# Dimension-first order of the query and key channels in a decoder layer's cross-attention

## The diff under test

The host orders the columns of the query and key weights dimension first (all heads of dimension 0, then of dimension 1, ...). The parts in DRAM are ordered sequence first, `[part, sequence, channel, token]`. So one packed row (16 heads of 256 tokens, or of 120 positions) is one piece of DRAM: 8192 or 3840 bytes, where it was 16 pieces of 512 or 240 bytes. `load_rows` puts all rows that use the same query part into one transfer (a part is read 3, 2 or 1 times), and the key parts 0 to `copies` - 1 beside it: 7 transfers for a sequence, where it was 13. The stores are now one for each chunk of 128 channels; their pieces in DRAM are 512 bytes for queries (before: 1024) and 240 bytes for keys (before: 1920). The three rows of maxima go in one transfer, where it was three.

```diff
@@ prepare_pass, SyncE
-                        sp.dma_start(dram["k_parts"][part].rearrange("(c p) s -> p c s", p=P)[:, :, some],
-                                     k_parts[:, part, :, some]).then_inc(s["stored"], 16)
+                        for c in range(CC):
+                            sp.dma_start(dram["k_parts"][part, seqs, c * P:(c + 1) * P, :].rearrange("b p s -> p b s"),
+                                         k_parts[:, part, c, some].rearrange("p (b s) -> p b s", s=S2)).then_inc(s["stored"], 16)
@@ load_rows
-    for r, (of_q, of_k) in enumerate(TERMS):
-        rows = slice(r * HD, (r + 1) * HD)
-        sp.dma_start(q_pack[rows, :, :], dram["q_parts"][of_q].rearrange("(h d) t -> d h t", d=HD)
-                     [:, :, bass.ds(b * T, T)]).then_inc(came, 16)
-        sp.dma_start(k_pack[rows, :, :], dram["k_parts"][of_k].rearrange("(h d) s -> d h s", d=HD)
-                     [:, :, bass.ds(b * S2, S2)]).then_inc(came, 16)
+    first = 0
+    for part in range(PARTS):
+        copies = PARTS - part
+        rows = slice(first * HD, (first + copies) * HD)
+        sp.dma_start(q_pack[rows, :, :], dram["q_parts"][part, b].rearrange("(o d h) t -> o d (h t)", o=1, d=HD)
+                     .to_broadcast([copies, HD, H * T])).then_inc(came, 16)
+        sp.dma_start(k_pack[rows, :, :], dram["k_parts"][0:copies, b].rearrange("r (d h) s -> r d (h s)", d=HD)).then_inc(came, 16)
+        first += copies
@@ project_pass, SyncE
-                        sp.dma_start(dram["q_parts"][part].rearrange("(c p) t -> p c t", p=P)[:, :, bass.ds(g * GN, GN)],
-                                     q_parts[i][:, part]).then_inc(s[f"out{i}"], 16)
+                        for c in range(CC):
+                            sp.dma_start(dram["q_parts"][part, g * GB:(g + 1) * GB, c * P:(c + 1) * P, :].rearrange("b p t -> p b t"),
+                                         q_parts[i][:, part, c, :].rearrange("p (b t) -> p b t", b=GB)).then_inc(s[f"out{i}"], 16)
@@ attention_pass, SyncE
-                    for part in range(PARTS):
-                        sp.dma_start(q_pack[b % SLOTTED][Q_ROWS + part:Q_ROWS + part + 1, :, :],
-                                     top_t[part * H:(part + 1) * H, :]).then_inc(s["top_in"], 16)
+                    sp.dma_start(q_pack[b % SLOTTED][Q_ROWS:Q_ROWS + PARTS, :, :], top_t[:]).then_inc(s["top_in"], 16)
@@ build
-    dram["q_parts"] = nc.dram_tensor("q_parts", [PARTS, C, N], BF16, kind="Internal").ap()
-    dram["k_parts"] = nc.dram_tensor("k_parts", [PARTS, C, B * S2], BF16, kind="Internal").ap()
+    dram["q_parts"] = nc.dram_tensor("q_parts", [PARTS, B, C, T], BF16, kind="Internal").ap()
+    dram["k_parts"] = nc.dram_tensor("k_parts", [PARTS, B, C, S2], BF16, kind="Internal").ap()
@@ layout, on the host
+    def by_dimension(w):
+        return np.ascontiguousarray(w.T.reshape(C, H, HD).transpose(0, 2, 1).reshape(C, C))
-        "Wq": np.ascontiguousarray(a["L0_xattn_Wq"].T),
-        "xWk": np.ascontiguousarray(a["L0_xattn_Wk"].T),
+        "Wq": by_dimension(a["L0_xattn_Wq"]),
+        "xWk": by_dimension(a["L0_xattn_Wk"]),
```

More of the change, by code:

```diff
@@ L241, in _ @@
                         sp.wait_ge(s[ready], done)
-                        sp.dma_start(dram["k_parts"][part].rearrange("(c p) s -> p c s", p=P)[:, :, some],
-                                     k_parts[:, part, :, some]).then_inc(s["stored"], 16)
+                        for c in range(CC):
+                            sp.dma_start(dram["k_parts"][part, seqs, c * P:(c + 1) * P, :].rearrange("b p s -> p b s"),
+                                         k_parts[:, part, c, some].rearrange("p (b s) -> p b s", s=S2)).then_inc(s["stored"], 16)
                 sp.wait_ge(s["w_o1_in"], 16)
-                sp.wait_ge(s["stored"], 16 * (1 + STORES * (1 + PARTS)))
+                sp.wait_ge(s["stored"], 16 * (1 + STORES * (1 + PARTS * CC)))
             @block.gpsimd
@@ L899 @@
 X_LEVELS, W_LEVELS = 32767.0, 127.0
-LOADED = 16 * (2 * len(TERMS) + 1)
+LOADED = 16 * (2 * PARTS + 1)
 SLOTTED = 5
@@ L970, in _ @@
                     if g == 1:
-                        sp.wait_ge(s["out0"], 16 * PARTS)
+                        sp.wait_ge(s["out0"], 16 * PARTS * CC)
                         sp.wait_ge(s["ones"], 2 * SLOTTED)
@@ L976, in _ @@
                     if g == 3:
-                        sp.wait_ge(s["out1"], 16 * PARTS)
+                        sp.wait_ge(s["out1"], 16 * PARTS * CC)
                         load_rows(sp, dram, q_pack[2], k_pack[2], 2, s["rows_in"])
@@ L980, in _ @@
                         load_rows(sp, dram, q_pack[3], k_pack[3], 3, s["rows_in"])
-                sp.wait_ge(s["out0"], 16 * PARTS * G // 2)
+                sp.wait_ge(s["out0"], 16 * PARTS * CC * G // 2)
                 sp.wait_ge(s["rows_in"], LOADED_BEFORE * LOADED)
                 sp.wait_ge(s["attention_in"], 2 * 16)
-                sp.wait_ge(s["out1"], 16 * PARTS * G // 2)
+                sp.wait_ge(s["out1"], 16 * PARTS * CC * G // 2)
             def wait_stored(eng, g, i):
                 if not isinstance(g, int) or g >= 2:
-                    eng.wait_ge(s[f"out{i}"], (g - i) * (16 * PARTS // 2))
+                    eng.wait_ge(s[f"out{i}"], (g - i) * (16 * PARTS * CC // 2))
             @block.gpsimd
@@ L1273, in rows_of_maxima @@
                     wait(dve, s["top_tr"], b)
-                    wait(dve, s["top_in"], b, 16 * PARTS, 16 * PARTS - 1, back=1)
+                    wait(dve, s["top_in"], b, 16, 15, back=1)
                     dve.tensor_copy(top_t[:], top_bank[0:PARTS * H, 0:T]).then_inc(s["top_t"], 1)
@@ L1344, in logits @@
                     if p == 0:
-                        wait(pe, s["top_in"], b, 16 * PARTS, 16 * PARTS - 1)
+                        wait(pe, s["top_in"], b, 16, 15)
                     if p < 2:
```

## What the kernel has to compute

```python
q = (tgt @ Wq.T).reshape(b, t, H, HD).transpose(0, 2, 1, 3)   # H = HD = 16, t = 256
k = (src @ Wk.T).reshape(b, s, H, HD).transpose(0, 2, 1, 3)   # s = 120
v = (src @ Wv.T).reshape(b, s, H, HD).transpose(0, 2, 1, 3)
scores = jnp.einsum('bhtd,bhsd->bhts', q, k) / np.sqrt(HD)
attn = jax.nn.softmax(jnp.where(mask, scores, -jnp.inf), axis=-1)
out = jnp.einsum('bhts,bhsd->bhtd', attn, v).transpose(0, 2, 1, 3).reshape(b, t, d) @ Wo.T
```

## Baseline

| | before |
|---|---|
| time, median of 3 (lowest to highest) | 974.39 us (972.2 to 980.12) |
| the profiled execution: its time, its span | 976.13 us, 974.3 us |
| busy: PE, VectorE (DVE), ScalarE (ACT), GpSimd (POOL) | 81%, 71%, 57%, 13% |
| transfers q_pack<-q_parts | 96 of 128 KB, median 6.4 us to landing |
| transfers k_pack<-k_parts | 96 of 60 KB, 6.6 us |
| transfers q_parts<-p_q_parts (store) | 24 of 256 KB, 6.8 us |
| transfers k_parts<-s_k_parts (store) | 6 of 480 KB, 7.3 us |
| transfers q_pack<-a_top_t (row maxima) | 48 of 8 KB, 6.0 us |
| for comparison, one transfer c_square<-in_fWk | 1024 KB, 4.9 us |
| PE idle ahead of the logits' matmuls (L1351), until q_pack<-a_top_t | 1.9 us in all |

### Profiler output for the unedited kernel

How to read it: one execution, slowest core, us unless ns; L and a number is a source line. 1 busy time by engine, 2 the same in 40 slices (tenths; PEclk the granted TensorE clock), 3 DMA queues, 4 the chain that set the end, 5 groups by cost and what they waited for, 6 DMA issues and landing times. The chain is left out here.

```text
span 974.3 us, 14880 instructions
## 1 busy us (share of the span) xinstructions
PE 787.0 (81%) x5200; PEld 600.7 (62%) x5200; DVE 694.0 (71%) x1112; ACT 551.3 (57%) x867; POOL 128.5 (13%) x100
## 2 busy tenths in 40 slices
PE   4745999999739999999995673499988984985898
PEld 3634888888528778888884331266666642442897
DVE  1372899989686768676754872677888846995797
ACT  1445999986545555445543452155555553775994
POOL 1000000000022201222205950000000002330000
PEclk9976999999869999999997787599999996997899
DMA  9520000000020000000005399859999500000012
GB/s 249 171 72 31 0 1 1 1 1 1 0 97 2 1 0 0 0 0 0 0 1 145 99 139 167 139 52 109 118 118 107 46 2 6 1 0 1 22 65 87
DMA packets 79689, 49.89 MB, mean 51 GB/s; under 512 B 30379, under 2 KB 79019, under 8 KB 79275
## 3 DMA queue, kind: packets, MB, share of 16 engines
q1 hardware_dynamic: 79635, 49.19, 32.3%
HBM read 33.37 MB, written 15.40 MB: 50 GB/s over the span
## 5 line engine op out<-in xcount | busy, mean ns | idle before, releaser
L865 PE MATMUL c_ps_h<-c_xk,c_wk 128*128 128x512 f32 x384 | 97.7, 404 | 19.0 <-DVE c_xk L804 9.6
L1255 DVE TENSOR_REDUCE a_top<-a_ps_s 128x4 f32<-128x480 f32 x128 | 78.5, 651 | 28.4 <-PE a_ps_s L1337 27.0
L865 PEld LDWEIGHTS c_ps_h<-c_xk,c_wk 128*128 128x128 f32 x384 | 69.8, 191 | 44.6 <-DVE c_square L830 20.5
L1236 ACT ACTIVATE a_probs<-a_ps_p 120x512 f32<-120x512 f32 x128 | 70.1, 590 | 42.7 <-PE a_ps_p L1351 42.5
L873 PE MATMUL c_ps_o<-c_wv,c_squares 128*128 128x256 f32 x768 | 94.2, 284 | 0.0
L873 PEld LDWEIGHTS c_ps_o<-c_wv,c_squares 128*128 128x128 f32 x768 | 92.7, 192 | 0.1
L1337 PE MATMUL a_ps_s<-k_pack,q_pack 97*128 97x120 bf16 x512 | 52.7, 232 | 33.0 <-PEq L953 19.2
L1683 PE MATMUL o_ps<-w_out,o_hi 128*128 128x256 f32 x256 | 62.9, 287 | 16.3 <-DVE o_lo L1651 16.2
L757 ACT ACTIVATE c_square<-c_ps_h 128x512 f32<-128x512 f32 x64 | 38.3, 598 | 60.9 <-PE c_ps_h L865 58.1
L1337 PEld LDWEIGHTS a_ps_s<-k_pack,q_pack 97*128 97x128 bf16 x512 | 35.9, 104 | 55.7 <-issue 30.5
L1683 PE MATMUL o_ps<-w_out,o_lo 128*128 128x256 f32 x256 | 61.8, 283 | 0.0
(11 more groups left out here) (261 smaller groups left out, 1806.9 us busy)
## 6 DMA issues: line engine op xcount, KB each, us to landing
q_pack<-q_parts SPq DMA_DIRECT2D x96, 128.0 KB, 6.4
q_parts<-p_q_parts SPq DMA_DIRECT2D x24, 256.0 KB, 6.8
k_pack<-k_parts SPq DMA_DIRECT2D x96, 60.0 KB, 6.6
xs<-in_x SPq DMA_DIRECT2D x4, 1024.0 KB, 12.9
out<-xs SPq DMA_DIRECT2D x16, 256.0 KB, 2.2
k_parts<-s_k_parts SPq DMA_DIRECT2D x6, 480.0 KB, 7.3
s_ctx<-in_ctx SPq DMA_DIRECT2D x2, 960.0 KB, 9.9
context_values<-s_values SPq DMA_DIRECT2D x2, 960.0 KB, 6.2
```

The source lines that it names most:

```text
L865: last = pe.matmul(ps_h[h % 2][:], w_k[w_part][:, k, h * P:(h + 1) * P], k_parts[x_part][:, k, :], start=(n == 0 and k == 0), stop=(n == l ...
L1236: act.activation(probs[:, p, :], ps_p[p % 2][0:S2, :], ACT.Exp, scale=HD ** -0.5).then_inc(s["probs"], 1)
L1255: dve.tensor_reduce(top[:, tile, quad * 4:quad * 4 + 4], ps_s[n % 2][:, 0:4 * S2].rearrange("p (h s) -> p h s", h=4), AX.X, ALU.max, negat ...
```

## Forecast, written ahead of the run

ScalarE's wait for stores queued behind loads was taken to bound the project pass, VectorE's chain the end of the prepare pass; 974.4 - 15 (project) - 1.5 (maxima) + 11.5 (key stores) = 969.4, predicted 969 us, range 956 to 985.

## Measured

New time over old: 1.1095, so slower.

The changed kernel takes 1082.78 us (median of 4 runs, 1077.83 to 1087.03) against 975.32 us before (4 runs); the ratio is 1.1095, 95% interval 1.1027 to 1.1163. The profiled execution's span is 1079.5 us, 105.2 us more than before.

What follows compares the result with a forecast made beforehand.

Steps and rivals of the forecast that it cites:

- A load of whole rows takes about 5 us, going by a 1024 KB transfer that took 4.9: Project pass: a load becomes some 200 pieces and 1.1 MB, about 5 us, where 3088 pieces cost 9.6 us.
- the project pass: ScalarE's wait for stores behind packed-row loads goes; the pass ends near 603.5 instead of 618.70, -15 us.
- A piece costs 49.7 ns whatever its size: DMA queue: when full, it moves 25773 pieces in 80 us, 49.7 ns a piece on each of 16 engines.
- Attention loses only 1.9 us to transfers, so faster loads bring little: Attention pass: the queue is full, but TensorE loses only 1.9 us to a transfer, so little gain there.
- The key stores in 240-byte pieces cost +11.5 us at the end of the prepare pass: Prepare pass end: three stores grow from 768 to 6144 pieces, take 19 us, and open the barrier about 11.5 us later.
- Maxima in one transfer, -1.5 us: Start of the attention pass: faster maxima were to give another -1.5 us.
- The strongest way to a slower kernel is dear key stores, 988 us: Prepare pass: 240-byte pieces written to DRAM cost twice 49.7 ns; it ends 30 us later, kernel 988 us.

## Afterwards

### Why the prediction was wrong

The forecast was 969 us (956 to 985), a shade faster; it was 1082.78, far outside the range. What slowed the kernel is shown: **grouping the rows of a part put the 3 or 2 copies first in the transfers' access patterns, and such a transfer runs on as few DMA engines.** With only the two outer dimensions swapped (16 dimensions first, then the copies; same 7 transfers, bytes and pieces) the kernel took 965.38 us, 1.1% less than the kernel before. With the merged query transfers kept and only the keys spread, by separate transfers or by a DRAM order that lets 48 rows follow at one step, it took 1022.87 and 1025.92 us (one execution each), and a sequence in attention 13.2 to 13.5 us instead of 16.7. The transfer records show the number of engines: in the attention pass of the changed kernel two or three pieces of the loads were in flight for 89% of the time, with the dimensions swapped 14 or more for 53% of it and none for 36%.

The Trainium skill, DMA: Bandwidth & Descriptors, states in the section Why a DMA increments its semaphore by 16 and not by 1 that a transfer runs on the largest number of engines up to 16 that divides the slowest dimension, other than size 1, of both access patterns, and that these are the lowest-numbered ones. By that rule merged transfers of 3 and 2 copies use 3 and 2 engines. The traces agree: two or three pieces were in flight, the share of 16 engines fell to 0.20 while the loads bound the pass, and every run moved as the outer size did. That it is always the same few engines is not seen directly, as the records do not name the engine. It fits that the pieces of a load that one engine would then carry, 33 of the queries and 33 of the keys, sum to the measured time: at the records' means (336 and 165 ns while at most three pieces are in flight, 459 and 216 ns for the one of each that comes from the 16 rows read once, which spread over all engines) they give 16.7 us, as measured. For the kernel with the key transfers apart the same sum, with 6 key pieces instead of 33, gives 13.1 us of 13.5.

Step by step:

- *A load of whole rows takes about 5 us, going by a 1024 KB transfer that took 4.9.* This step failed. A load took 16.6 us and more, longer than the 9.6 us allowed for the old one. The yardstick was a transfer with 128 partitions outermost; the two larger new ones for queries and for keys begin with 3 and 2. Even with the dimensions swapped a load took 6.5 to 7.1 us, so 5 us was too little on all engines as well. The forecast looked at pieces and bytes, and not at how a pattern is shared out. Its consequences were the project pass, +28.9 us where -15 was forecast (ScalarE waited 53.4 us for query stores behind the loads, before 24.0), and the attention pass, +75.9 us where -1.5 was forecast (TensorE waited 50.4 us for rows).
- *A piece costs 49.7 ns whatever its size.* Also wrong, and hidden by the first. That number was an average, mainly over two sizes. The transfer records of the kernel before, in the same 80 us, have medians of 41 ns for 240 bytes and 85 ns for 512: twice the time for twice the bytes. So fewer, longer pieces were not the gain they seemed: with a transfer of 16 whole rows for each product a load still took 8.6 to 9.7 us, the kernel gained 0.5% (972.45 against 977.19 us), and ScalarE still waited 20.8 us for stores.
- *Attention loses only 1.9 us to transfers, so faster loads bring little.* Right for the kernel before and for faster loads, but that bound says nothing of slower ones. Loads had been issued every 10.7 us, once a sequence, and with the faster loads of the swapped dimensions it was still 10.6; a load of 16.6 us had no room there and set the pace.
- *The key stores in 240-byte pieces cost +11.5 us at the end of the prepare pass.* The mechanism was right, that the stores would end the pass; the size was too large. VectorE's chain ended at 72.83 us and the next pass began at 78.82, a gap of 6.0 us; before, the gap was 0.5. The stores cost about 5.5 us; the pass ended only 1.2 us later than before, because the chain itself was 4.2 us earlier in this execution. That was luck: with the dimensions swapped the chain was only 0.9 us earlier, and the pass ended 4.8 us later than before. The stores of the second half took 14.7 us from their first piece to their last byte, not 19, and a piece has a median of 21 ns.
- *Maxima in one transfer, -1.5 us.* In the changed kernel TensorE waited 10.2 us, once, for the first of them. In the kernel with the dimensions swapped that wait is gone, and the attention pass is 1.7 us shorter than before.
- *The strongest way to a slower kernel is dear key stores, 988 us.* The loss sat in the loads, the part that had been booked as the gain.

With all engines in use, that is, with the dimensions swapped, the rest of the sum comes out roughly: the project pass is 11.2 us shorter than before where 15 was forecast (83.6 against 94.8 us from its first memset of the packed queries; ScalarE still waits 13.4 us for stores), attention 1.7 us shorter, and the prepare pass ends 4.8 us later where 11.5 was forecast. That this kernel's 965.38 us comes near 969 is partly luck, as gain and loss had both been put too high.

### What to carry to other kernels

Before merging transfers, look at the outermost dimension of both access patterns: put one that 16 divides there, and let copies or parts come second, even if the rows on the chip must be reordered for it. When transfers bind and the DMA share is low, count the engines in use before counting bytes. Price a new transfer by a row of its own shape, and never take a price per piece from an average over several sizes.

### What the runs showed of the hardware that was not expected

- Sixteen engines filling 16 partitions are much less than 16 times one engine: a piece of 8192 bytes had a median of 312 ns in the changed kernel with two or three in flight (700 to 800 us), 1015 ns with one transfer of 16 rows for each product (660 to 730), and 644 ns with transfers that span 48, 32 and 16 partitions (660 to 730). Why was not separated from the number of transfers in flight.
- In the changed kernel pieces of 240 bytes stored from 128 partitions had a median of 21 ns, and pieces of 512 bytes of the query stores 27 ns, while pieces of those sizes that were loaded into 16 partitions in the kernel before, with the queue full, had 41 and 85 ns. The direction and the load on the queue differ too, and no run separates them from the partitions.
